# Causal score tiles of 32 queries x 4 heads in the second attention of a two-layer block

**Profiler page.** The page is one execution under the profiler, slowest core; times in us unless marked ns, Lnnn a source line. Parts: engine busy times, 40 slices in busy tenths (PEclk is TensorE's granted clock), DMA queues, the critical chain, the costliest instruction groups (busy, mean ns, idle before and its releaser), DMA issues. The chain is left out here.

```text
span 1173.1 us, 17733 instructions; the slowest of 8 cores (1167.2 to 1173.1 us)
## 1 busy us (share of the span) xinstructions
PE 1062.9 (91%) x5483; PEld 889.5 (76%) x5483; DVE 859.7 (73%) x1836; ACT 676.8 (58%) x1558; POOL 659.6 (56%) x511
## 2 busy tenths in 40 slices
PE   3989999999899999999989999998797788788877
PEld 2778888888788888888878888886475667567655
DVE  5358868878877887886886787787587566665657
ACT  5467657756655765665755676563661455444455
POOL 3566736845755773673675476562763365644343
PEclk9999999999999999999999999999988998989989
DMA  8111421312131132142212113201421243432631
GB/s 248 50 36 47 117 73 55 106 48 73 55 107 63 61 102 73 46 117 64 63 54 55 41 50 82 55 1 44 146 63 54 89 118 99 122 111 90 197 110 46
DMA packets 76811, 94.87 MB, mean 81 GB/s; under 512 B 5712, under 2 KB 40528, under 8 KB 76720
## 3 DMA queue, kind: packets, MB, share of 16 engines
q1 hardware_dynamic: 76720, 93.75, 26.8%
HBM read 93.21 MB, written 0.26 MB: 80 GB/s over the span
## 5 line engine op out<-in xcount | busy, mean ns | idle before, releaser
L551 ACT ACTIVATE a_prob<-a_prob,a_neg 128x384 f32<-128x384 f32 (+3 forms) x256 | 141.3, 555 | 173.4 <-DVE a_neg L680 173.4
L481 POOL TENSOR_TENSOR a_rope<-a_rope,a_sin 128x512 f32<-128x512 f32 x72 | 93.0, 1291 | 212.5 <-ACT a_rope L532 212.5
L715 DVE SCALAR_TENSOR_TENSOR all_acc<-a_ps_x,a_inv,all_acc 128x512 f32<-128x512 f32 x236 | 176.4, 747 | 21.6 <-PE a_ps_x L64 3.6
L673 DVE CUSTOM_DVE_ANT_0 a_prob<-wide_ps_wide,a_mask 128x384 f32<-128x384 f32 (+3 forms) x256 | 112.6, 485 | 46.0 <-PE wide_ps_wide L64 46.0
L62 PE MATMUL a_ps_x<-a_wo_lo,a_oT_hi 128*128 128x512 f32 x256 | 112.1, 438 | 13.1 <-DVE a_rope L623 8.9
L697 DVE TENSOR_TENSOR a_pT_lo<-a_ps_t,a_pT_hi 128x384 fp32r<-128x384 f32 (+1 forms) x192 | 109.1, 596 | 11.3 <-ACT a_pT_hi L560 5.6
L484 POOL TENSOR_TENSOR a_rope<-a_rope 128x512 f32<-128x512 f32 x72 | 94.4, 1311 | 13.6 <-DVE a_rope L623 2.9
L64 PE MATMUL a_ps_x<-a_wo_hi,a_oT_hi 128*128 128x512 f32 x256 | 100.6, 393 | 0.0
L63 PE MATMUL a_ps_x<-a_wo_hi,a_oT_lo 128*128 128x512 f32 x256 | 100.4, 392 | 0.0
L469 POOL TENSOR_TENSOR a_wo_lo<-wide_ring,a_wo_hi 128x512 fp32r<-128x512 f32 x65 | 84.6, 1302 | 23.8 <-ACT a_wo_hi L524 23.8
L843 PE MATMUL a_ps_t<-all_ident,a_prob 128*128 128x128 f32 x640 | 91.1, 273 | 3.4 <-DVE a_pT_lo L697 3.4
(11 more groups left out here) (361 smaller groups left out, 3368.1 us busy)
## 6 DMA issues: line engine op xcount, KB each, us to landing
wide_ring<-in_L_attn_w_q SPq DMA_DIRECT2D x64, 256.0 KB, 3.1
wide_ring<-in_L_attn_w_o SPq DMA_DIRECT2D x64, 256.0 KB, 2.8
all_x<-in_L_wmod SPq DMA_DIRECT2D x11, 1024.0 KB, 7.2
wide_ring<-in_L_attn_w_lv SPq DMA_DIRECT2D x32, 256.0 KB, 3.0
wide_ring<-in_L_attn_w_lo SPq DMA_DIRECT2D x32, 256.0 KB, 2.6
wide_ring<-in_L_ffn_w SPq DMA_DIRECT2D x24, 256.0 KB, 2.9
wide_ring<-in_L_attn_w_k SPq DMA_DIRECT2D x16, 256.0 KB, 3.0
wide_ring<-in_L_attn_w_v SPq DMA_DIRECT2D x16, 256.0 KB, 3.1
```

The source lines that it names most:

```text
L481: pool.tensor_tensor(swapped[:, n % 2], swapped[:, n % 2], k["sin"][:], ALU.mult).then_inc(sin_done, 1)
L551: act.activation(row, row, ACT.Exp, bias=neg[:, u % 2, i:i + 1], scale=SCALE, accum_out=total[:, u % 4, i:i + 1]).then_inc(exp_done, 1)
L673: dve.tensor_tensor_reduce(prob[:, u % 2, SCORE_AT[i]:SCORE_AT[i] + (i + 1) * P], ps_s[:, bank, at:at + (i + 1) * P], k["mask"][:, S - (i ...
L715: dve.scalar_tensor_tensor(total_to[:, t, :], bank_of(item), inv[:, u % 4, t:t + 1], total_to[:, t, :], ALU.mult, ALU.add).then_inc(bank_f ...
```

**Old kernel.**

| what | value |
| --- | --- |
| time before, median of 3 runs | 1175.61 us (1173.4 to 1175.71) |
| span of the profiled execution, slowest core (core 2) | 1173.1 us |
| spans of the eight cores | 1167.2 to 1173.1 us |
| TensorE busy | 1062.9 us (91%) |
| VectorE busy | 859.7 us (73%) |
| ScalarE busy | 676.8 us (58%) |
| GpSimd busy | 659.6 us (56%) |
| DMA, mean over the span | 81 GB/s |

**Reference program.**

```python
q = (h @ w_q).reshape(B, S, Hkv, g, D)           # B=2, S=512, H=512, Hkv=8, g=4, D=128
k = (h @ w_k).reshape(B, S, Hkv, D)
v = (h @ w_v).reshape(B, S, Hkv, D)
scores = jnp.einsum('bqhgd,bkhd->bhgqk', q, k) * scale
scores = jnp.where(causal, scores, -jnp.inf)
probs = softmax(scores, axis=-1)
attn = jnp.einsum('bhgqk,bkhd->bqhgd', probs, v).reshape(B, S, Hq * D)
x = x + ga * (attn @ w_o)
```

**Modification.** Inside each group the 128 own queries of the 4 heads are laid out by token block: a score tile now holds 32 queries of one block x 4 heads and reaches only over the keys up to that block, so the four tiles are 128, 256, 384 and 512 keys wide. They are packed into three PSUM banks, and the same three banks take the ten transposes that are left. The queries are put into the new order when they are split, the output is put back when it is split. In TensorE's order the scores of group g+1 come ahead of the value product of group g; behind that product stand the transposes of the values of g+1, and the query and key projections of g+2, ahead of the transposes of g+1. The projections rotate through three banks instead of two, the probabilities have one buffer instead of two, and the weights are loaded and split in another order. `SCORE_BANK`, `SCORE_ORDER`, `SCORE_AT`, `PT_AT` and `PT_PIECES` are those of the first attention: `[(1, 384), (2, 0), (1, 0), (0, 0)]`, `(2, 0, 3, 1)`, `[0, 128, 384, 768]`, `[0, 512, 896, 1152, 1280]` and `[(0,), (1,), (2, 3)]`. In the longer blocks below the removed lines are left out, since they stand in the kernel above.

```diff
@@ -1218,12 +1218,14 @@
 def own_pieces():
-    pieces = []
-    for g in range(-2, GROUPS):
+    pieces = [("k", 0, 0)] + [("q", 0, c) for c in range(NC)] + [("v", 0, 0)]
+    for g in range(-1, GROUPS):
+        if g + 2 < GROUPS:
+            pieces += [("k", g + 2, 0)] + [("q", g + 2, c) for c in range(NC)]
         if g >= 0:
             pieces += [("wo", g, h) for h in range(GH)]
         if g + 2 < GROUPS:
-            pieces += [("k", g + 2, 0), ("v", g + 2, 0)] + [("q", g + 2, c) for c in range(NC)]
+            pieces += [("v", g + 2, 0)]
     return pieces
...
     WS = 8
+    BANKS = 3
     pieces = own_pieces()
     piece_n = {piece: n for n, piece in enumerate(pieces)}
-    order = []
-    for g in range(GROUPS):
-        order += [("k", g), ("vT", g), ("q", g), ("v", g), ("qT", g)]
+    order = [("k", 0), ("q", 0), ("vT", 0), ("qT", 0), ("v", 0)]
+    for g in range(1, GROUPS):
+        order += [("q", g), ("k", g), ("qT", g), ("vT", g), ("v", g)]
     use = {item: n + 1 for n, item in enumerate(order)}
-    KEYS_FROM = [OC * j for j in range(TB)]
+    PARTS = len(PT_PIECES)
...
-        kT, v, qT = sc.split("kT", [P, 2, S]), sc.split("v", [P, 2, TB * HD]), sc.split("qT", [P, 2, GH * P])
+        kT, v, qT = sc.split("kT", [P, 2, S]), sc.split("v", [P, 2, TB * HD]), sc.split("qT", [P, 2, TB * P])
...
-        prob = sc.sb("prob", [P, 2, GH, S])
-        pT = sc.split("pT", [P, TB, GH, P])
+        prob_and_h = sc.sb("prob", [P, NC, S])
+        prob = prob_and_h[:].rearrange("p c s -> p (c s)")
+        pT = sc.split("pT", [P, PT_AT[4]])
         oT = sc.split("oT", [P, GH * P])
         gated = misc[:, 0]
-        mx, neg, total, inv = (sc.sb(n, [P, 2, GH]) for n in ("mx", "neg", "total", "inv"))
-        ps_s, ps_t = ps_wide[:, 0:2], ps_wide[:, 2:4]
-        ps_x = sc.ps("ps_x", [P, 2, 512])
-        ps_o = sc.ps("ps_o", [P, GH, P])
+        mx, neg, total, inv = (sc.sb(n, [P, 2, TB]) for n in ("mx", "neg", "total", "inv"))
+        ps_s, ps_o = ps_wide[:, 0:3], ps_wide[:, 3]
+        ps_x = sc.ps("ps_x", [P, BANKS, 512])
...
-            return ps_x[:, (use[item] - 1) % 2, :]
+            return ps_x[:, (use[item] - 1) % BANKS, :]
...
-        def own(t, j):
-            return t.rearrange("p (h q) -> p h q", h=GH)[:, :, KEYS_FROM[j]:P]
+        def heads_first(t):
+            return t.rearrange("p (h t q) -> p h t q", h=GH, t=TB)
+        def tiles_first(t):
+            return t.rearrange("p (t h q) -> p h t q", h=GH, t=TB)
+        def row(i):
+            return prob[:, SCORE_AT[i]:SCORE_AT[i] + (i + 1) * P]
+        def pT_part(pc):
+            return slice(PT_AT[PT_PIECES[pc][0]], PT_AT[PT_PIECES[pc][-1] + 1])
...
+                def pT_high(g, pc):
+                    if g < 0:
+                        return
+                    part = pT_part(pc)
+                    act.wait_ge(pT_done, PARTS * g + pc + 1)
+                    wait(act, o_done, g)
+                    act.activation(pT.hi[:, part], ps_s[:, pc, 0:part.stop - part.start], ACT.Copy).then_inc(pT_hi, 1)
...
                 for g in range(-1, GROUPS):
...
+                    split_existing(("k", g + 2, 0))
+                    for c in range(NC):
+                        split_existing(("q", g + 2, c))
                     if g + 1 < GROUPS:
                         high(("k", g + 1))
...
+                    pT_high(g, 0)
+                    split_existing(("wo", g, 0))
+                    split_existing(("wo", g, 1))
+                    pT_high(g, 1)
+                    split_existing(("wo", g, 2))
+                    pT_high(g, 2)
+                    split_existing(("wo", g, 3))
                     if g + 1 < GROUPS:
...
                         high(("qT", g + 1))
...
+                    split_existing(("v", g + 2, 0))
+                    if g + 1 < GROUPS:
+                        exponentials(g + 1, 0)
+                        exponentials(g + 1, 1)
                     if g >= 0:
                         act.wait_ge(o_done, g + 1)
                         wait(act, wo_done, GH * g)
...
+                        act.activation(heads_first(oT.hi[:]), tiles_first(ps_o), ACT.Copy).then_inc(o_hi, 1)
+                    if g + 1 < GROUPS:
+                        high(("v", g + 1))
...
+                def maxima(g, half):
+                    for n in (2 * half, 2 * half + 1):
+                        i = SCORE_ORDER[n]
+                        bank, at = SCORE_BANK[i]
+                        dve.wait_ge(scored, TB * g + max(n + 1, 2))
+                        wait(dve, pT_done, PARTS * g)
                         dve.sem_inc(dve_waits, 1)
...
+                        dve.tensor_tensor_reduce(row(i), ps_s[:, bank, at:at + (i + 1) * P], mask[:, S - (i + 1) * P:S], 1.0,
+                                                 LOWEST, ALU.add, ALU.max, mx[:, g % 2, n:n + 1]).then_inc(masked, 1)
+                    dve.wait_ge(masked, TB * g + 2 * half + 2)
+                    at = slice(2 * half, 2 * half + 2)
                     dve.tensor_scalar(neg[:, g % 2, at], mx[:, g % 2, at], -SCALE, None, ALU.mult).then_inc(neg_done, 1)
...
+                def probabilities(g, half):
+                    at = slice(2 * half, 2 * half + 2)
+                    dve.wait_ge(exp_done, TB * g + 2 * half + 2)
                     dve.reciprocal(inv[:, g % 2, at], total[:, g % 2, at]).then_inc(inv_done, 1)
...
+                    dve.wait_ge(inv_done, 2 * g + half + 1)
+                    for n in (2 * half, 2 * half + 1):
+                        i = SCORE_ORDER[n]
+                        dve.tensor_scalar(row(i), row(i), inv[:, g % 2, n:n + 1], None, ALU.mult).then_inc(norm_done, 1)
+                def pT_low(g, pc):
+                    part = pT_part(pc)
+                    dve.wait_ge(pT_hi, PARTS * g + pc + 1)
+                    dve.tensor_tensor(pT.lo[:, part], ps_s[:, pc, 0:part.stop - part.start], pT.hi[:, part].bitcast(F32),
+                                      ALU.subtract).then_inc(pT_lo, 1)
...
                 dve.wait_ge(const_in, 16)
                 for g in range(-1, GROUPS):
...
                     if g + 1 < GROUPS:
+                        if g >= 0:
+                            copy(("q", g + 1), q_rows)
                         low(("k", g + 1))
+                        if g < 0:
+                            copy(("q", g + 1), q_rows)
+                            copy(("vT", g + 1), vT)
                     if g >= 0:
...
+                        for pc in range(PARTS):
+                            pT_low(g, pc)
                     if g + 1 < GROUPS:
...
+                        low(("qT", g + 1))
+                        if g >= 0:
+                            copy(("vT", g + 1), vT)
+                        maxima(g + 1, 0)
+                        maxima(g + 1, 1)
+                        probabilities(g + 1, 0)
+                        probabilities(g + 1, 1)
                     if g >= 0:
...
+                        dve.wait_ge(o_hi, g + 1)
+                        dve.tensor_tensor(heads_first(oT.lo[:]), tiles_first(ps_o), heads_first(oT.hi[:]).bitcast(F32),
+                                          ALU.subtract).then_inc(o_lo, 1)
                     if g + 1 < GROUPS:
                         low(("v", g + 1))
...
+                    wait(pe, bank_free, use[item] - BANKS)
...
+                def scores(g):
+                    if g >= GROUPS:
                         return
                     pe.wait_ge(bank_free, use["qT", g])
...
+                    wait(pe, pT_lo, PARTS * g)
+                    (qh, ql), (kh, kl) = target(("qT", g)), target(("k", g))
+                    for i in SCORE_ORDER:
+                        bank, at = SCORE_BANK[i]
+                        mm3(pe, ps_s[:, bank, at:at + (i + 1) * P], (qh[:, i * P:(i + 1) * P], ql[:, i * P:(i + 1) * P]),
+                            (kh[:, 0:(i + 1) * P], kl[:, 0:(i + 1) * P]), True, True).then_inc(scored, 1)
...
+                def transposes(g, pc):
+                    if g < 0:
+                        return
+                    pe.wait_ge(norm_done, TB * (g + 1))
+                    for j in PT_PIECES[pc]:
+                        for i in range(j, TB):
+                            at = PT_AT[j] - PT_AT[PT_PIECES[pc][0]] + (i - j) * P
+                            last = pe.transpose(ps_s[:, pc, at:at + P], row(i)[:, j * P:(j + 1) * P], ident[:])
                     last.then_inc(pT_done, 1)
...
+                def output(g):
+                    if g < 0:
+                        return
+                    wait(pe, o_lo, g)
+                    for j in range(TB):
+                        if j < PARTS:
+                            pe.wait_ge(pT_lo, PARTS * g + j + 1)
+                        part = slice(PT_AT[j], PT_AT[j + 1])
+                        last = mm3(pe, ps_o[:, j * P:S], v[:, g % 2, j * HD:(j + 1) * HD], pT[:, part], j == 0, j == TB - 1)
+                    last.then_inc(o_done, 1)
```

(116 more changed lines are left out.)

28 lines of the change are left out of this document (removed).

**Forecast.** A TensorE-VectorE loop was taken to bound each 24.63 us group of heads. Saving 3.5 + 1.5 + 1.0 + 0.5 = 6.5 us in seven groups, 45 us, plus about 3 at the ends, gave 1127 us from 1175.6, range 1106 to 1148.

**After the run.** New time over old: 0.9576, so faster.

The ratio of the time to that of the kernel before is 0.9576 (95% interval 0.9554 to 0.9598); with 1175.67 us before that is 1125.8 us. In some executions, of either kernel, cores of one die or of both show a lower granted clock than the others and take longer; the ratios leave such executions out, which the plain median of the changed kernel's five (1172.43 us) does not. The profiled execution's span is 1122.1 us against 1173.1, 51.0 us less; cores 0 to 3 have a median of 1118.3 us against 1171.0.

The account below looks back on a forecast made before the run.

Parts of the forecast that it names:

- A stop of 4.55 us and slow matmuls behind it bound the group: Second attention: TensorE stands 4.55 us before the transposes until VectorE normalises; about 1 us of it was to stay.
- the slow stretch: After that stop, 512-column passes take 0.63 us instead of 0.40, about 2 us a group; most was to go.
- VectorE's softmax of 10.1 us, 8.5 over the narrower tiles: Maxima, negations and normalisations of a group: 10.1 us before, put at 8.5 over 1280 columns, as small operations don't shrink.
- The scores ahead of the value product, and the projections, cover the softmax: Remaining scores, value product, value transposes and two projections, about 8.5 us of TensorE, cover the softmax behind the last scores.
- A single chain of some 17 us from normalisation to normalisation: Risk: one probabilities buffer and one chain over transposes, low parts, next scores and softmax, some 17 us, may eat some gain.
- 3 us more saved at the ends: About 3 us at the ends, where the first group has less cover and the last is as serial as before.
- Late weight pieces make a group 26 us: Strongest way to the other side: late pieces in ScalarE's order leave the chain uncovered; 1187 us; slower given 0.05.

**Why the prediction was right on the time, and where its steps missed.**

The forecast was 1127 us with a range of 1106 to 1148; measured was a ratio of 0.9576 (0.9554 to 0.9598), 1125.8 us. The main cause: a loop between TensorE and VectorE, 24.63 us long for a group of heads, became shorter than TensorE's own work of 16.8 us, and the stop of 4.55 us in each group went. About half of the gain came from a change of order that the forecast had not priced: GpSimd's weight splits no longer run beside VectorE's softmax. In the kernel before, with the splits moved out of the softmax and all else left, the normalisation of 512 columns took 484 ns instead of 1267, the stop ahead of the transposes 1.08 us instead of 4.55, and cores 0 to 3 were 24.6 us faster, where the whole change made them 52.7 us faster (1171.0 to 1118.3). Putting TensorE's work of the full tiles back into the changed kernel cost 11.2 us. If the two simply add, 17 us remain, which weren't taken apart further: the kernel before with moved splits still has 2.3 us of stops in a group, and a steady group of the changed one has none. Which of the other parts took them away, the new order of the projections, the third bank for them or VectorE's narrower operations, no run shows.

Point by point:

- **A stop of 4.55 us and slow matmuls behind it bound the group: right.** The stop is gone, the mean granted clock of a group rose from 0.93 to 1.00, and a pass of 512 columns behind the transposes takes 0.39 us where it took 0.63. Of the 7.8 us a group that were saved, 4.55 are the stop, 1.69 TensorE's work (a group with that work put back takes 18.51 us against 16.82), and the 1.6 left over is put down to the slow stretch. The forecast had 3.5, 1.5 and 1.5, in all 6.5: the stop, of which 1 us was to stay, is the term that was mis-sized.
- **VectorE's softmax of 10.1 us, 8.5 over the narrower tiles: wrong.** Its maxima, negations and normalisations take 4.0 us, and 4.7 us pass from the first to the last. The step that failed is the reading of 1267 and 1164 ns as the price of a normalisation and a negation. They were mostly a wait: 2 columns took nearly as long as 512, and a negation ended where one of GpSimd's instructions did; in the last group of the kernel before, where GpSimd stood, a negation took 0.17 us and a pair of normalisations 0.88. The narrower tiles are some 1.2 us of the fall (0.8 in the maxima, 0.4 in the normalisations at 484 ns for 512 columns). The Trainium skill says in "SBUF — State Buffer", section "Who interferes with whom", that VectorE in a 2-port mode and GpSimd take a shared pair of ports as an exclusive lock for a whole instruction, while the other waits, and counts `tensor_scalar` operations among those that can enter such a mode. The traces agree: the normalisation, such an operation, took 1267 ns beside GpSimd and 484 to 487 without it, and the maxima, which read PSUM, 684 and 678.
- **The scores ahead of the value product, and the projections, cover the softmax: half right.** With the scores put behind the value product again a group of the changed kernel still took 16.82 us. With 6.6 us of operations added to VectorE ahead of the maxima, a group took 21.2 to 21.6 us with the scores in either place. What TensorE does between the scores and the transposes covers the short softmax; that the scores stand ahead of the value product gave nothing.
- **A single chain of some 17 us from normalisation to normalisation: right in kind, wrong in its terms.** From the run with the operations added on VectorE the loop is estimated at 15.5 us (21.4 us a group, less the 5.9 by which they lengthened it), and where it binds TensorE stops twice in a group, ahead of the transposes and ahead of the scores. With the softmax at 8.5 us the forecast left some 8.5 for the rest of the loop; with 4.7 measured, the rest is 10.8 by this estimate.
- **3 us more saved at the ends: wrong.** The stretch ahead of the first scores lost 0.8 us and the last group 0.2 us; the seven steps between, which the forecast put at 45 us, saved 50.4, 7.2 us each.
- **Late weight pieces make a group 26 us: didn't come.** GpSimd has 12.6 us of work in a group of 16.8, and TensorE never stops in it. The margin is only the 1.3 us by which the loop is shorter.

That the time came out within 2 us of the forecast is luck: two misses met, too little for the stop and too much for the ends. It is luck too that the cover held. With a softmax of 8.5 us, as forecast, the loop would by the estimate above be 19.3 us, 2.5 more than TensorE's work, where the forecast left a stop of 1 us.

**What to carry to other kernels.**

Before an instruction's mean duration goes into a sum, look at its smallest shape and at what ran beside it: a negation of 2 columns that took 1.16 us was a wait, and it went with a change that only reordered another engine's work. The trace of the kernel before held the answer: in its last group, with GpSimd standing, the same negation took 0.17 us. Where GpSimd prepares weights beside VectorE, try its pieces where VectorE reads PSUM (the maxima took 684 ns beside a split and 678 without) or stands, and keep them out of the chain that ends last. The slack of a loop isn't the distance from one operation to its user: here that was 3.8 us, and the loop had some 1.3. And measure each part of a combined change alone: one part of this one, the scores ahead of the value product, gave nothing.

**What the runs showed of the hardware that was not expected.**

- A VectorE operation from SBUF to SBUF on 2 columns took 0.17 us when GpSimd stood and, in the kernel before, up to 1.21 us when it split a weight, about as much as one of 512 columns (1267 ns in the mean). The reciprocal of 2 columns took 0.15 us at 1000.56 us of the kernel before, in the middle of a GpSimd instruction (999.72 to 1001.16): it didn't wait.
- GpSimd paid too, but less: its split took 1.44 us beside the normalisations of the kernel before and 1.29 to 1.30 in the changed one.
- After stops of 4.55 us passes of 512 columns took 0.63 us instead of 0.39; in the kernel before with moved splits, where TensorE stopped for about 1 us twice in each group, none took more than 0.51 behind either and the granted clock of the group stayed at 1.00. In between the length of the stop alone doesn't tell: behind one of 1.99 us ahead of the changed kernel's last output products (1064.72) six passes took 0.63 us, behind one of 2.13 us with the longer chain on VectorE (1024.20) none did.
